# Four attention walks over a graph: gathers of node rows in groups that wait for the landing of the group ahead

## The chip, the cores and the metric

The kernel runs on one core of one Trainium2 chip, as one program of 80381 instructions. The metric is the device time of one execution in microseconds (us); less is better. The engines meant below are TensorE (PE, matrix products), VectorE (DVE), ScalarE (ACT), GpSimd (POOL) and SyncE (SP); each works through its own list of instructions in order, and they meet only at semaphores, counters that an instruction or a transfer raises and that another instruction waits for. Transfers run on 16 DMA engines.

## The reference

The reference is a network of four layer pairs over 3125 nodes of 256 numbers and 50000 edges. Each pair is a graph attention and a mixture of experts:

```
x = x + L0_gnn(layernorm(x), edges)      # graph attention
x = x + L0_ffn(layernorm(x))             # mixture of experts
x = x + L1_gnn(...); x = x + L1_ffn(...)
x = x + L2_gnn(...); x = x + L2_ffn(...) # L2_gnn is two attentions, one after the other
x = x + L3_gnn(...); x = x + L3_ffn(...) # L3_gnn has edge attributes, another form of attention

# one attention of L0, L1 and L2:
h      = x @ W                                        # 8 heads of 32, or 1 of 256
e      = leaky_relu(a_src[src] + a_dst[dst], 0.2)     # one logit per edge and head
alpha  = softmax of e over the edges with the same dst
out[d] = sum over edges with dst = d of alpha * h[src]
```

So each attention needs, for every edge, the row of `h` of the edge's source node. Sources are random; the edges are sorted by destination.

## The kernel before

The edges are laid out, sorted by destination, as 416 tiles of 128 edges, such that no tile crosses a block of 128 destination nodes. Places left over at the end of the layout are padding, with source index 0. `K.src_t` holds the source index of every edge, one column per tile.

`gat_edges` is one attention's pass over all edges, here called a walk. It is called four times, for L0, L1 and twice for L2, and the tiles in the trace are named `l0_edges`, `l1_edges` (both shown as `l_edges`), `l2a_edges` and `l2b_edges`. A walk goes over 26 chunks (`NCK`) of 16 tiles (`CK`), and each chunk has four groups (`NG4`) of four tiles (`GR`).

What GpSimd does in a walk is issue gathers and nothing else: for each tile one indirect transfer at L780 that fetches 128 rows of `h_rows` (264 numbers of 4 bytes, 1056 bytes a row) into a slot of `stage`, which has room for three chunks (`SL`). From the fourth chunk on, a group first waits until the slot is free: for `msg_built` (VectorE has used up the group that lay there) and, by group, `lg_turned`, `ends_placed` or `inits_made`. Each transfer raises the semaphore `gathered` of its slot by 16 when it has landed; so a chunk that has landed whole has raised it by 256.

The reader is VectorE. In `logits` (L831 to L839) it sums the expanded destination terms into `ad` (L834), waits until the whole chunk has been gathered (L835), and adds `ad` to the source terms in `stage` (`z`, L837). Then come maxima per segment (`tile_ends`, `tile_tops`, `edge_maxima`) and exponents; in `weigh` (L899) VectorE multiplies the rows of a group with the weights into `msg`; TensorE sums them by destination with a one-hot matrix (L1087), and VectorE adds the sums to `acc` (L918). All of this is laid out by hand so that chunk c is summed while the logits of chunk c + 1 are made; a chunk's `logits` come before most of the sums of the chunk ahead, in VectorE's order. The chunks 0 to 23 run in loops on VectorE (six chunks a turn), ScalarE and TensorE (two chunks a turn); GpSimd's list is written out in full.

SyncE moves three other things per chunk, 512 KB each: `rel_b` (L801, each edge's place in its block, needed for the one-hot matrices), `ea` (L809, edge attributes for the last layer, whose product with a weight is made on the side in these walks), and `e_rows` (L796, storing that product). Each waits for a step of VectorE, TensorE or ScalarE.

A semaphore given back by one phase is cleared before it is used again; `clear_semaphores` (L106) clears the whole range five times in the program.

Of the kernel before, what the change touches and what calls it, by code (L numbers as in the profile page):

```python
# [48 lines left out]
CK = 16  # L49
NCK = STEPS // CK  # L50
GR = 4
# [656 lines left out]
def gat_edges(nc, K, name, h_rows, adp, acc, loops, part):  # L708
# [3 lines left out]
    NG4 = CK // GR  # L712
    SUM0 = 16
    SL, PER = 3, 6
    assert (NCK - 2) % PER == 0 and PER % SL == 0 and PER % 2 == 0
    with Phase(nc, name) as ph:
# [14 lines left out]
        f = ph.sb("f", [HEADS, 1])  # L731
# [24 lines left out]
        ps_init, ps_f = ps_w[:, 2 * P + 2 * CK:2 * P + 2 * CK + 2], ps_w[:, 2 * P + 2 * CK + 2:]  # L756

        rel_in = [ph.sem(f"rel_in{m}") for m in range(2)]
        gathered = [ph.sem(f"gathered{m}") for m in range(SL)]
        (cleared, hotT_built, expanded, lg_made, lg_turned, ends_made, ends_placed, topc_made, tops_spread, f_made, diag_made, f_placed,  # L760
         inits_made, maxed, max_turned, x_made, p_made, scaled, hot_near, hot_built, msg_built, w_placed, summed, added, dv) = (
            ph.sem(s) for s in ("cleared", "hotT_built", "expanded", "lg_made", "lg_turned", "ends_made", "ends_placed", "topc_made", "tops_spread",
# [3 lines left out]
        with nc.Block() as block:  # L766
            @block.gpsimd
            def _(pool):
                for c in range(NCK):
                    for g in range(NG4):  # L770
                        if c >= SL:
                            pool.wait_ge(msg_built, NG4 * (c - SL) + g + 1)
                            if g == 1:
                                pool.wait_ge(lg_turned, c - SL + 2)
                            elif g == 2:
                                pool.wait_ge(ends_placed, c - SL + 2)
                            elif g == 3:
                                pool.wait_ge(inits_made, c - SL + 2)
                        for u in range(g * GR, (g + 1) * GR):
                            nc.gpsimd.indirect_dma_start(out=stage[:, c % SL, u, :], out_offset=None, in_=h_rows,  # L780
                                                         in_offset=bass.IndirectOffsetOnAxis(ap=K.src_t[:, c * CK + u:c * CK + u + 1], axis=0)).then_inc(gathered[c % SL], 16)

            @block.sync
            def _(sp):
# [35 lines left out]
            def _(dve):  # L820
# [10 lines left out]
                def logits(c, j, i):  # L831
                    m = i % 2
                    dve.wait_ge(expanded, c + 1)
                    nc.vector.tensor_reduce(ad[:], ps_ad[:].rearrange("p k j h -> p k h j"), AX.X, ALU.add).then_inc(dv, 1)  # L834
                    dve.wait_ge(gathered[i % SL], j * (PER // SL * 16 * CK) + (i // SL * 16 * CK + 16 * CK))  # L835
                    dve.wait_ge(dv, c * STEP + 1)
                    nc.vector.tensor_tensor(z[:], stage[:, i % SL, :, HW:RW], ad[:], ALU.add).then_inc(dv, 1)  # L837
                    dve.wait_ge(dv, c * STEP + 2)
                    nc.vector.scalar_tensor_tensor(lg[:, m], z[:], 0.2, z[:], ALU.mult, ALU.max).then_inc(lg_made, 1)  # L839
# [82 lines left out]
                def chunk(c, j, i, after):  # L922
                    weigh(c, i, 0)
                    blks = block_ids(nc, mybir.EngineType.DVE, K, c)
                    rescale(c, blks[0])
                    if after >= 1:
                        logits(c + 1, j, i + 1)
                    for g, step in enumerate((tile_ends, tile_tops, edge_maxima)):
                        weigh(c, i, g + 1)
                        if after >= 1:  # L930
                            step(c + 1, i + 1, adds(c, g, blks))
                        else:
                            for u in range(GR):
                                adds(c, g, blks)(u)
                    if after >= 1:
                        exponents(c + 1, i + 1)
                    if after >= 2:
                        nodes_hot(c + 2, j, i + 2)
                    for u in range(GR):
                        adds(c, GR - 1, blks)(u)  # L940
# [4 lines left out]
                dve.sem_inc(added, GR)  # L945
                nodes_hot(0, 0, 0)
                logits(0, 0, 0)
                for step in (tile_ends, tile_tops, edge_maxima):
                    step(0, 0, lambda u: None)
# [562 lines left out]
def gat_layer(nc, K, name, w_view, att, att_heads, eps, bias, part, relu=False):  # L1512
    with Phase(nc, name + "_attn") as keep:
        heads = Heads(nc, keep, name, False)
        gat_nodes(nc, K, name, heads, w_view, att, att_heads, K.x)
        acc = keep.sb("acc", [P, NT + 1, HW])
        gat_edges(nc, K, name + "_edges", heads.rows, heads.adp, acc, False, part)
        finish_gat(nc, K, name + "_fin", acc, eps, bias, K.x, relu)


def gat_pair(nc, K, name, w_views, atts, att_heads, eps, biases, parts):
    with Phase(nc, name + "_attn") as keep:
        a, b = (Heads(nc, keep, name + s, True) for s in "ab")
        gat_nodes(nc, K, name + "a", a, w_views[0], atts[0], att_heads[0], K.x)
        with Phase(nc, name + "a_sums") as sums:
            acc = sums.sb("acc", [P, NT + 1, MWL])
            gat_edges(nc, K, name + "a_edges", a.rows, a.adp, acc, True, parts[0])
            mid = sums.sb("mid", [P, NT, D])
            finish_gat(nc, K, name + "a_fin", acc, eps, biases[0], mid, False, False, a.rows, a.own)
            gat_nodes(nc, K, name + "b", b, w_views[1], atts[1], att_heads[1], mid, False)  # L1530
        acc = keep.sb("acc", [P, NT + 1, MWL])
        gat_edges(nc, K, name + "b_edges", b.rows, b.adp, acc, True, parts[1])
        finish_gat(nc, K, name + "b_fin", acc, eps, biases[1], K.x, False, True, b.rows, b.own)
# [1725 lines left out]
```

## Time and profile before

| | |
|---|---|
| median of 3 runs | 6340.42 us (6330.71 to 14270.59) |
| the profiled execution | 6332.49 us, span 6330.7 us |
| mean granted TensorE clock | 0.864 of full speed |
| busy share of the span | PE 73%, DVE 61%, POOL 47%, ACT 37% |
| the four walks' gathers (L780) | 1664, 1611.6 us of GpSimd |

How to read the profile: the span is the time from the first to the last instruction. A row of the list of groups has a line of the kernel, an engine, an operation, the tile written and those read, the count, then the busy time in all and the mean in ns, then the idle time of the engine just before these instructions and what ended most of it. "issue" means that the engine waited for nothing that the profile shows, POOLq and the like are an engine's instruction queue. GpSimd's busy time for a gather is the time in which it issues the transfer, not that of the transfer. The share of busy time is an average over stages with different limits; the walks are four stages of some 530 us, and the chain of work that ended last lies in the last layer, outside of them.

### The profile page before, as it was taken

The page shows a single profiled execution, that of the slowest core. Times are in us where ns is not written, and L with a number is a line of the kernel's source. Part 1 is how long each engine was busy: PE and PEld are TensorE (multiplying, and loading weights), DVE is VectorE, ACT ScalarE, POOL GpSimd, SP SyncE. Part 2 cuts the span into 40 slices and gives each one's busy share as a digit, 9 for nine tenths or more (in the row PEclk, how much of TensorE's full clock was granted, in tenths as well). Part 3 has the DMA queues.
Part 4 walks back from the last instruction along what each step waited for, and adds up shares of the span by engine and source line. Part 5 has one row for each costly group of instructions (what it writes and reads, how often), then busy time and mean ns, then how long its engine had stood idle before and what let it go on. Part 6 is the DMA issues. An engine that isn't in the chain of part 4 may idle for free. (4 is left out here: it accounts for less than half of the span.)

```text
span 6330.7 us, 80381 instructions
## 1 busy us (share of the span) xinstructions
PE 4621.4 (73%) x19379; PEld 3214.7 (51%) x19380; DVE 3879.0 (61%) x8350; ACT 2370.3 (37%) x5733; POOL 3004.0 (47%) x2942
## 2 busy tenths in 40 slices
PE   0688659638875768866786588879975555487999
PEld 0455436425554645544554444447863333366776
DVE  4587733357875358775877688861148887793111
ACT  0354412125552145533554355542202222472333
POOL 1577532447770067755775477740007776350000
PEclk9899859869997889987998699989996675796999
DMA  4465423235660056644655122210019999461000
GB/s 121 148 189 182 122 70 127 89 110 180 189 177 19 4 167 181 188 126 148 190 179 147 31 35 35 35 25 7 7 66 387 380 381 310 141 211 11 15 10 25
DMA packets 563286, 817.76 MB, mean 129 GB/s; under 512 B 108537, under 2 KB 441943, under 8 KB 562791
## 3 DMA queue, kind: packets, MB, share of 16 engines
q0 software_dynamic: 141088, 377.21, 21.0%
q1 hardware_dynamic: 397914, 425.15, 20.8%
q10 hardware_dynamic: 23952, 11.93, 0.7%
q8 instruction: 93, 1.52, 0.1%
q14 instruction: 239, 1.95, 0.1%
HBM read 656.93 MB, written 157.49 MB: 129 GB/s over the span
## 5 line engine op out<-in xcount | busy, mean ns | idle before, releaser
L780 POOL DMA_INDIRECT l_edges_stage<-l_h_rows,src_t x832 | 806.1, 969 | 355.1 <-issue 248.4
L2517 POOL DMA_INDIRECT l_edge_kv<-l_kv_rows,src_t x416 | 473.0, 1137 | 664.9 <-POOLq L2425 533.5
L2939 POOL DMA_INDIRECT l_gate_edges_srow<-l_gate_src_rows,l_gate_edges_idx x512 | 487.1, 951 | 221.8 <-issue 155.8
L1087 PE MATMUL l_edges_ps_sum<-l_edges_msg,l_edges_hot 128*128 128x264 f32 x1664 | 515.3, 441 | 97.4 <-DVE l_attn_acc L918 54.4
L2570 PE MATMUL l_edge_ps_q<-l_q_q,l_edge_hot 128*128 x832 | 348.9, 592 | 284.2 <-ACT l_edge_hot L2558 284.1
L3075 PE MATMUL l_gate_edges_ps<-l_gate_edges_wide,l_gate_edges_hot_lo 128*128 128x500 f32 x1024 | 449.8, 593 | 82.3 <-DVE l_gate_edges_wide L3001 82.3
L780 POOL DMA_INDIRECT l2a_edges_stage<-l2a_h_rows,src_t x416 | 403.3, 970 | 177.9 <-issue 123.1
L780 POOL DMA_INDIRECT l2b_edges_stage<-l2b_h_rows,src_t x416 | 402.2, 967 | 168.7 <-issue 123.1
L2570 PEld LDWEIGHTS l_edge_ps_q<-l_q_q,l_edge_hot 128*128 128x128 f32 x832 | 235.5, 296 | 397.3 <-issue 349.4
L1087 PEld LDWEIGHTS l_edges_ps_sum<-l_edges_msg,l_edges_hot 128*128 128x128 f32 x1664 | 297.0, 206 | 255.8 <-DVE l_attn_acc L918 170.7
L918 DVE TENSOR_TENSOR l_attn_acc<-l_attn_acc,l_edges_ps_sum 128x264 f32 x832 | 349.8, 420 | 80.6 <-DVE l_attn_acc L918 34.1
L2698 DVE SCALAR_TENSOR_TENSOR x<-l_experts_psb,l3f_g,x 128x256 f32<-128x256 f32 x200 | 96.7, 484 | 434.4 <-PE l_experts_psb L2729 434.4
L3075 PEld LDWEIGHTS l_gate_edges_ps<-l_gate_edges_wide,l_gate_edges_hot_lo 128*128 128x128 f32 x1024 | 191.5, 192 | 300.7 <-issue 267.1
L2767 ACT ACTIVATE l_experts_hT<-l_experts_psa,l_experts_sc_pair 128x320 f32<-128x320 f32 x320 | 195.3, 611 | 355.4 <-PE l_experts_psa L2720 334.9
L3001 DVE TENSOR_TENSOR l_gate_edges_wide<-l_gate_edges_hot_hi,l_gate_edges_val 128x500 f32<-128x500 f32 x512 | 305.3, 668 | 2.2
L1087 PE MATMUL l2a_edges_ps_sum<-l2a_edges_msg,l2a_edges_hot 128*128 128x272 f32 x832 | 260.1, 444 | 53.9 <-DVE l2a_sums_acc L918 23.8
L1087 PE MATMUL l2b_edges_ps_sum<-l2b_edges_msg,l2b_edges_hot 128*128 128x272 f32 x832 | 259.8, 444 | 53.2 <-DVE l_attn_acc L918 25.1
L899 DVE TENSOR_TENSOR l_edges_msg<-l_edges_stage,l_edges_ps_p 128x1056 f32<-128x1056 f32 x208 | 259.4, 1247 | 28.5 <-issue 27.6
L1045 PE MATMUL l_edges_ps_e<-l_edges_we,l_edges_eaT 128*128 128x256 f32 x768 | 209.8, 420 | 79.9 <-issue 79.9
L965 ACT ACTIVATE l_edges_hot<-col,nrel_t 128x128 f32<-128x128 f32 x832 | 263.9, 388 | 0.0
L1887 PE MATMUL l_experts_psb<-l_experts_w,l_experts_hT 128*128 128x256 f32 x1200 | 263.6, 379 | 0.0
L1925 ACT ACTIVATE l_experts_hT<-l_experts_psa,l_experts_b 128x320 f32<-128x320 f32 x240 | 124.9, 522 | 369.9 <-PE l_experts_psa L1877 369.9
(799 smaller groups left out, 10570.9 us busy)
## 6 DMA issues: line engine op xcount, KB each, us to landing
l_edge_e<-e_rows SPq DMA_DIRECT2D x416, 128.0 KB, 6.5
l_val_rows<-l_edge_vj SPq DMA_DIRECT2D x104, 512.0 KB, 10.3
l_agg_stage<-l_val_rows SPq DMA_DIRECT2D x52, 1024.0 KB, 5.6
l_edges_rel_b<-rel_rows SPq DMA_DIRECT2D x52, 512.0 KB
l_edges_ea<-in_edge_attr SPq DMA_DIRECT2D x48, 512.0 KB, 5.0
e_rows<-l_edges_e_s SPq DMA_DIRECT2D x48, 512.0 KB, 5.9
l_experts_w<-in_L_ffn_w SPq DMA_DIRECT2D x32, 512.0 KB, 5.0
l_gate_edges_lo_b<-l_gate_edges_lo_rows SPq DMA_DIRECT2D x64, 256.0 KB, 3.3
```

The lines of the kernel that those rows point to most:

```text
L780: nc.gpsimd.indirect_dma_start(out=stage[:, c % SL, u, :], out_offset=None, in_=h_rows, in_offset=bass.IndirectOffsetOnAxis(ap=K.src_t[:, ...
L899: nc.vector.tensor_tensor(msg[:, g % 2, :, 0:HW].rearrange("p u (h c) -> p u h c", c=HC), stage[:, i % SL, g * GR:(g + 1) * GR, 0:HW].rear ...
L918: nc.vector.tensor_tensor(to, to, ps_sum[u][:], ALU.add).then_inc(added, 1)
L965: ins = nc.scalar.activation(hot[:, g, u, :], K.col[:], ACT.Abs, bias=K.nrel_t[:, bass.ds(t, 1)])
L1045: last = nc.tensor.matmul(ps_e[0:n, u * D:(u + 1) * D], eaT[:, u, k, 0:n], we[:, k, :], start=(k == 0), stop=(k == DC - 1))
L1087: nc.tensor.matmul(ps_sum[u][:], hot[:, g, u, :], msg[:, g % 2, u, :], start=True, stop=True).then_inc(summed, 1)
L1887: last = nc.tensor.matmul(psb[(v * GT + t) % 2][:], hT[:, v % 2, f, t * P:(t + 1) * P], w2_s[:, a, f, :], start=(f == 0), stop=(f == FC - 1))
L2517: nc.gpsimd.indirect_dma_start(out=kv[:, m, u, :], out_offset=None, in_=kv_rows, in_offset=bass.IndirectOffsetOnAxis(ap=K.src_t[:, n * EB ...
L2570: last = nc.tensor.matmul(ps_q[2 * s + u // 2][:, u % 2, :], hot[:, s, u * P:(u + 1) * P], q[:, bass.ds(ids[n % 4 * EB + u], 1), :].rearra ...
L2939: nc.gpsimd.indirect_dma_start(out=srow[:, n % 4, u, :], out_offset=None, in_=src_rows, in_offset=bass.IndirectOffsetOnAxis(ap=idx[:, n * ...
L3001: nc.vector.tensor_tensor(wide[:, s, u], bcast(hot_hi[:, n % 3, u, :], GV), val[s][:, u, :].unsqueeze(1).to_broadcast([P, NT, GV]), ALU.mu ...
L3075: nc.tensor.matmul(flat, hot_lo[:, n % 2, u, :], wide[:, n % 2, u].rearrange("p t f -> p (t f)"), start=False, stop=False).then_inc(summed, 1)
```

## The change

Two things in `gat_edges`. The semaphore `gathered`, one per slot of `stage`, becomes one per slot and group (three by four). And from the second group of a walk on, GpSimd waits, ahead of the waits for a free slot, until the group that it issued just before has landed whole: 16 for each of its four gathers, times the uses of that slot so far. VectorE's wait for a whole chunk becomes four waits, one per group.

```diff
@@ -756,7 +756,7 @@
-        gathered = [ph.sem(f"gathered{m}") for m in range(SL)]
+        gathered = [[ph.sem(f"gathered{m}_{g}") for g in range(NG4)] for m in range(SL)]
@@ -768,6 +768,9 @@
             def _(pool):
                 for c in range(NCK):
                     for g in range(NG4):
+                        if c or g:
+                            past, at = divmod(c * NG4 + g - 1, NG4)
+                            pool.wait_ge(gathered[past % SL][at], 16 * GR * (past // SL + 1))
                         if c >= SL:
                             pool.wait_ge(msg_built, NG4 * (c - SL) + g + 1)
@@ -778,7 +781,7 @@
                         for u in range(g * GR, (g + 1) * GR):
                             nc.gpsimd.indirect_dma_start(out=stage[:, c % SL, u, :], out_offset=None, in_=h_rows,
-                                                         in_offset=bass.IndirectOffsetOnAxis(ap=K.src_t[:, c * CK + u:c * CK + u + 1], axis=0)).then_inc(gathered[c % SL], 16)
+                                                         in_offset=bass.IndirectOffsetOnAxis(ap=K.src_t[:, c * CK + u:c * CK + u + 1], axis=0)).then_inc(gathered[c % SL][g], 16)
@@ -832,7 +835,8 @@
                     dve.wait_ge(expanded, c + 1)
                     nc.vector.tensor_reduce(ad[:], ps_ad[:].rearrange("p k j h -> p k h j"), AX.X, ALU.add).then_inc(dv, 1)
-                    dve.wait_ge(gathered[i % SL], j * (PER // SL * 16 * CK) + (i // SL * 16 * CK + 16 * CK))
+                    for g in range(NG4):
+                        dve.wait_ge(gathered[i % SL][g], j * (PER // SL * 16 * GR) + (i // SL * 16 * GR + 16 * GR))
                     dve.wait_ge(dv, c * STEP + 1)
                     nc.vector.tensor_tensor(z[:], stage[:, i % SL, :, HW:RW], ad[:], ALU.add).then_inc(dv, 1)
```

## Rows read from the trace of the kernel before

**Rows 1.** The page's list of costliest groups, the gathers of the walks.

```profile
L780 POOL DMA_INDIRECT l_edges_stage<-l_h_rows,src_t x832 | 806.1, 969 | 355.1 <-issue 248.4
...
L780 POOL DMA_INDIRECT l2a_edges_stage<-l2a_h_rows,src_t x416 | 403.3, 970 | 177.9 <-issue 123.1
L780 POOL DMA_INDIRECT l2b_edges_stage<-l2b_h_rows,src_t x416 | 402.2, 967 | 168.7 <-issue 123.1
```

**Rows 2.** Busy time by stretch: the four walks, from first to last gather.

```profile
core 0: us, PE busy (x) PEld busy (x) DVE busy (x) ACT busy (x) POOL busy (x), PEclk, DMA share, GB/s
202.72:732.69 529.97, 414.62 (x2024) 279.80 (x2025) 405.32 (x934) 253.78 (x640) 403.48 (x416) 0.91 0.61 183
...
2895.34:3424.08 528.74, 410.22 (x2017) 273.00 (x2018) 413.39 (x959) 264.86 (x734) 402.24 (x416) 0.93 0.61 182
sum 2117.47, PE 1651.90 PEld 1108.92 DVE 1635.87 ACT 1037.86 POOL 1611.50; mean PE 412.98 PEld 277.23 DVE 408.97 ACT 259.46 POOL 402.87
```

**Rows 3.** Line L780: what ended GpSimd's idle time (us, times).

```profile
  issue: 494.7, 1623
...
  DVE l_edges_msg L899: 4.6, 15
```

**Rows 4.** GpSimd in order of time: start, length, idle time before.

```profile
222.00 0.96 POOL L780 DMA_INDIRECT l_edges_stage<-l_h_rows,src_t  x1 [0.31 <-issue]
223.26 0.96 POOL L780 DMA_INDIRECT l_edges_stage<-l_h_rows,src_t  x1 [0.30 <-issue]
...
731.73 0.95 POOL L780 DMA_INDIRECT l_edges_stage<-l_h_rows,src_t  x1 [0.31 <-issue]
...
1566.59 1.05 POOL L780 DMA_INDIRECT l_edges_stage<-l_h_rows,src_t  x1 [0.30 <-issue]
...
2347.64 0.95 POOL L780 DMA_INDIRECT l2a_edges_stage<-l2a_h_rows,src_t  x1 [0.30 <-issue]
```

**Rows 5.** VectorE in order of time, the logit sums at L837.

```profile
224.83 0.29 DVE L837 TENSOR_TENSOR l_edges_z<-l_edges_stage,l_edges_ad 128x128 f32<-128x128 f32 x1 [9.22 <-DMA l_edges_stage<-l_h_rows,src_t]
...
371.11 0.29 DVE L837 TENSOR_TENSOR l_edges_z<-l_edges_stage,l_edges_ad 128x128 f32<-128x128 f32 x1
...
411.28 0.29 DVE L837 TENSOR_TENSOR l_edges_z<-l_edges_stage,l_edges_ad 128x128 f32<-128x128 f32 x1 [0.18 <-DMA l_edges_stage<-l_h_rows,src_t]
...
741.55 0.29 DVE L837 TENSOR_TENSOR l_edges_z<-l_edges_stage,l_edges_ad 128x128 f32<-128x128 f32 x1 [8.53 <-DMA l_edges_stage<-l_h_rows,src_t]
...
1573.03 0.29 DVE L837 TENSOR_TENSOR l_edges_z<-l_edges_stage,l_edges_ad 128x128 f32<-128x128 f32 x1 [1.83 <-DMA l_edges_stage<-l_h_rows,src_t]
...
2350.62 0.29 DVE L837 TENSOR_TENSOR l2a_edges_z<-l2a_edges_stage,l2a_edges_ad 128x128 f32<-128x128 f32 x1 [2.30 <-DMA l2a_edges_stage<-l2a_h_rows,src_t]
```

**Rows 6.** VectorE, then GpSimd in order of time: a gather behind a real wait.

```profile
3561.99 0.43 DVE L2948 TENSOR_SCALAR l_gate_edges_idx<-l_gate_edges_e_f 128x512 uint32<-128x512 f32 x1
...
3562.69 0.98 POOL L2939 DMA_INDIRECT l_gate_edges_srow<-l_gate_src_rows,l_gate_edges_idx  x1 [66.05 <-DVE l_gate_edges_idx L2948]
```

**Rows 7.** SyncE in order of time: one chunk's three issues in the third walk.

```profile
2340.49 0.37 SPq L809 DMA_DIRECT2D l2a_edges_ea<-in_edge_attr  x1
2340.91 0.51 SPq L796 DMA_DIRECT2D e_rows<-l2a_edges_e_s  x1
2341.46 0.50 SPq L801 DMA_DIRECT2D l2a_edges_rel_b<-rel_rows  x1
```

**Rows 8.** Busy time by stretch: beside SyncE's transfers, between them, a walk's end.

```profile
2343.00:2350.00 7.00, 5.04 (x35) 3.66 (x34) 4.69 (x10) 3.15 (x10) 5.33 (x6) 1.00 0.97 344
702.00:712.00 10.00, 9.19 (x55) 6.20 (x53) 8.82 (x23) 3.85 (x10) 7.56 (x9) 1.00 0.38 101
...
725.00:730.00 5.00, 4.19 (x19) 2.59 (x18) 4.40 (x14) 0.87 (x2) 3.78 (x5) 1.00 0.87 84
```

**Rows 9.** Lines L2298, then L2939 (gathers elsewhere): from issue to landing.

```profile
DMA to landing us min/median/max: 2.7/2.8/8.4
...
DMA to landing us min/median/max: 2.3/2.4/4.7
```

**Rows 10.** Line L111, the clearing of semaphores: ns min/median/max, first and last start.

```profile
L111 POOLq EVENT_SEMAPHORE_RANGE_CLEAR  x5: 180/889/889, 150.4 to 4619.0; - x5
```

## Prediction

> **What bounds the kernel now.** I began with the page's list of costliest groups. The gathers of the attention walks at L780 stand there three times, 1664 gathers in all, about 0.97 us of GpSimd each, and the idle time before them is nearly all put down to "issue", that is, to nothing that another engine did [rows 1]. The busy table over each walk's gathers then says what a walk is: 416 gathers fill 528.7 to 530.0 us, the four walks together 2117.5 us, a third of the span [rows 2]. VectorE is busy for some 409 us of each of these stretches, so it is close behind, but not full.
>
> The view of line L780 settles who paces whom. Of the 1664 gaps in front of a gather, 1623 are issue gaps of 494.7 / 1623 = 0.30 us. The semaphore wait on VectorE's product of the stage buffer (`msg_built`) is named in 15 gaps of the first two walks, for 4.6 us together, which is again 0.30 each: the wait was satisfied before GpSimd came to it [rows 3]. So GpSimd never stands still for a free stage slot. It issues one gather every 0.96 + 0.30 = 1.26 us, 20.2 us per chunk of 16, from a walk's first to its last [rows 4]. VectorE, where it hardly waits (0.18 us is the wait at the end of this stretch), takes (411.28 - 371.11) / 2 = 20.1 us per chunk [rows 5]. The two run at nearly one pace; GpSimd, with no wait to take up a delay, has no slack at all. The logit sum at L837 is the first reader of a gathered chunk, and it is there that VectorE waits, for the landing.
>
> **The change, part by part.**
>
> *The wait.* In each walk 103 of the 104 groups now wait until the group ahead has landed. What stands behind this wait in GpSimd's order is all the rest of the walk's gathers and nothing else; who waits for those is VectorE's L837, and through it the whole chunk. A group's cost today is four slots of 1.26 us. With the wait it is the same four issues, then the time from the end of the fourth issue to its landing (call it L), then the restart. The restart is bought already: where GpSimd really waited for a semaphore ahead of a gather, VectorE's instruction ended at 3561.99 + 0.43 = 3562.42 and the gather began at 3562.69, 0.27 us later, as long as the ordinary gap of 0.30 [rows 6]. So each wait adds L and nothing more.
>
> *The size of L.* The trace has no landing time for these gathers, since they share a count, but L837 waits for a chunk's last gather, and so shows it. Lightest: the 16th gather of the first walk ends at 222.00 + 0.96 = 222.96, L837 starts at 224.83: 1.87 us [rows 4, 5]. Once per chunk SyncE issues three transfers of 512 KB within 1 us [rows 7], and for some 7 us after that the DMA engines are full (share 0.97 at 344 GB/s, against 0.38 at 101 GB/s between such bursts) [rows 8]. Beside a burst VectorE truly waited until 2350.62 - 2348.59 = 2.03 us after the issue in one chunk, and until 1573.03 - 1567.64 = 5.39 us in another [rows 4, 5]. Bounds for L: below, 2.7 - 0.95 = 1.75 us from the fastest landing of the 1 KB-row gather at L2298, and 2.3 - 0.95 = 1.35 from the much smaller rows of L2939 [rows 9]; above, 5.39. I take 1.87 for three groups of a chunk, because their rows have the same shape and a quiet DMA, and for the one group that meets the burst the middle of 2.03 and 5.39, 3.71. A group's mean L is (3 x 1.87 + 3.71) / 4 = 2.33 us. A burst of 7 us is about as long as a new group (5.04 + 2.33 = 7.37), so that one landing per chunk falls into it is the natural count.
>
> The Trainium skill, page "DMA: Bandwidth & Descriptors", section "Anatomy of one DMA — SWDGE (gpsimd) path", fits a GpSimd-issued transfer by 2.0 us plus its bytes over 436 GB/s, 2.31 us for one of these gathers; counted from the start of the issue that would leave 1.35 us behind it and give an estimate of 6332 + 4 x 101 x 1.35 = 6880 us. The trace differs: 1.87 is the shortest that L837 shows [rows 5].
>
> *The end of a walk.* From about 720 us the DMA engines are 0.87 busy while moving only 84 GB/s [rows 8]; the last tiles are padding, whose source index is 0 throughout, so one row is read again and again. At 84 GB/s a gather of 128 x 1056 bytes takes 1.61 us, more than its issue slot, and the last one (issued until 731.73 + 0.95 = 732.68) is waited for until 741.55, 8.9 us, already today [rows 4, 5]. The last three groups, from 731.73 - 11 x 1.26 = 717.9 on, need 23.7 us to VectorE's restart now. With the wait each needs 0.96 + 4 x 1.61 + about 0.9 + 0.3 = 8.7 us, 26.1 together: +2.4, and not three times 2.33, because the backlog is paid today.
>
> *The separate counts.* VectorE waits on four semaphores in place of one, three of them long satisfied, 104 times; even at a full 0.30 us each (GpSimd's gap as a bound) that is 0.9 us per chunk. It lies beside the GpSimd wait: with a chunk every 29.5 us VectorE has some 9 us to spare. If that cover were gone it would cost 104 x 0.9 = 94 us. The nine further semaphores per walk meet the range clear, 0.889 us each and five in the kernel [rows 10]: nothing. Stage slots free earlier than they are wanted, so the old waits on `msg_built`, `lg_turned`, `ends_placed` and `inits_made` stay satisfied. SyncE's transfers wait on VectorE, TensorE and ScalarE steps of the chunk and follow the slower pace. No engine but GpSimd issues anything more.
>
> *The sum.* Per walk 101 x 2.33 + 2.4 = 237.7 us; four walks 951 us. Against the profiled execution's 6332.5 us (span 6330.7) this is 7283 us. The profiled time lies 8 us under the median of the runs shown, 6340.4, and 2 above their fastest, so I leave it there.
>
> **Rivals.**
>
> *All landings at the floor.* The slower pace thins the traffic, the burst falls while GpSimd issues and not while it waits, and every L is 1.75 to 1.87: 6332 + 4 x (101 x 1.87 + 2.4) = 7097, or 7049 with 1.75. For it: the 2.03 us beside a burst. Against: 5.39. The skill's same page, section "Latency and other measured facts", has HBM access at 0.2 us on average and 2 us under high load, so that a lighter load shortens a transfer's fixed part; it points to this side, and the spread from 1.87 to 5.39 agrees [rows 4, 5]. Chance 0.22.
>
> *Bursts that hit two groups.* With VectorE waiting for each chunk, the three transfers drift apart and touch two landings: L = (2 x 1.87 + 3.71 + 5.39) / 4 = 3.21, so 6332 + 4 x (101 x 3.21 + 2.4) = 7638. For it: many dependencies gate SyncE's three transfers separately. Against: they are issued within 1 us now [rows 7]. Chance 0.14.
>
> *Not slower.* GpSimd would have to arrive at each group's wait after the landing, that is, be held by a full stage buffer for at least L per group. It decides from the point where VectorE's chunk exceeds 4 x (5.04 + 2.33) = 29.5 us; the rows have it at 20.1 [rows 5]. If so, the time is 6332 us. All gaps are issue gaps [rows 3], so 0.01.
>
> *Faster.* The only gain in reach is that issues are no longer stretched: the groups' means exceed 0.954 by some 0.015 us, about 25 us over 1664 gathers [rows 1], which a landing of 0.02 us or more per group undoes. Chance 0.01. That the wait does nothing is excluded by its value: 64 per group and use of the slot is exactly the group's own increments.
>
> **How the numbers follow.** The forecast, 7283 us, has 0.62. The range takes in the floor rival down to 1.75 us without the tail (6332 + 707 = 7039) and goes up to a mean L of about 3.0, part of the way to the second rival (6332 + 4 x (101 x 3.0 + 2.4) = 7554): 7040 to 7550, with about 0.15 outside. Two per cent, about what a measurement of this kernel can tell from no change, is 127 us. Slower by more than that 0.98, within it 0.01, faster 0.01.
>
> **What would show it.** In the new profile a walk's 416 gathers should take about 760 us in place of 529, one gap of about 2.6 us (L plus 0.30) ahead of every fourth gather, put down to the DMA of the stage buffer, and 0.30 us ahead of the other three. VectorE should wait some 9 us at L837 in each chunk, and the walks' busy times in us should hardly change. Stages outside the walks should keep their length. The forecast is wrong if the gaps ahead of every fourth gather are put down to VectorE, if a walk stays near 530 us, or if the mean gap lies outside 2.0 to 3.3 us.

## The result and the profile after

The changed kernel takes 7189.45 us (median of 8 runs, 7178.52 to 7205.69) against 6332.93 us before: a ratio of 1.1353, 95% interval 1.134 to 1.1366. The forecast was 7283 us, range 7040 to 7550. The profiled execution takes 7193.2 us, 860.7 more than the one of before.

First the busy table over the four walks, from the first to the last gather, which answers to [rows 2]; the first two figures of a row are the stretch and its length:

```profile
200.14:950.34 750.20, 455.96 (x2030) 317.49 (x2030) 408.35 (x934) 260.34 (x651) 401.59 (x416) 0.79 0.44 130
1576.42:2334.93 758.51, 452.43 (x2030) 313.31 (x2030) 408.02 (x934) 260.14 (x651) 399.24 (x416) 0.79 0.44 129
2685.06:3430.46 745.40, 468.35 (x2030) 320.73 (x2030) 417.51 (x959) 274.51 (x750) 402.10 (x416) 0.79 0.44 131
3544.38:4291.53 747.15, 466.99 (x2024) 318.29 (x2024) 417.80 (x959) 272.57 (x747) 400.81 (x416) 0.79 0.44 130
sum 3001.26, PE 1843.73 PEld 1269.82 DVE 1651.69 ACT 1067.57 POOL 1603.73; mean PE 460.93 PEld 317.46 DVE 412.92 ACT 266.89 POOL 400.93
```

The walks grow by 3001.3 - 2117.5 = 883.8 us. GpSimd's own busy time hardly changes (1603.7 against 1611.5), so the growth is idle time. Counted on to each walk's last logit sum, the four stretches are 2151.8 us before and 3017.5 after, 865.8 more; all stretches outside them are 4178.9 before and 4173.9 after, 5.0 less. TensorE's mean granted clock in the walks falls from between 0.91 and 0.93 of full speed to 0.79, and its busy time there grows from 1651.9 to 1843.7 us; GpSimd's gaps, below, end with landings and not with TensorE.

Line L783 (L780 before) says what ended GpSimd's idle time, as [rows 3] did (us, times):

```profile
  DMA l_edges_stage<-l_h_rows,src_t: 476.7, 188
  issue: 380.3, 1248
  DMA l2b_edges_stage<-l2b_h_rows,src_t: 221.7, 89
  DMA l2a_edges_stage<-l2a_h_rows,src_t: 220.9, 90
  POOLq L593: 195.8, 4
  PE l_edges_ps_w L1067: 35.7, 17
  PE l2b_edges_ps_w L1067: 29.6, 14
  PE l2a_edges_ps_w L1067: 27.3, 13
  DVE l_edges_msg L903: 5.3, 1
```

Without POOLq (the start of a walk) there are 1248 gaps of 0.30 us and 412 others, as many as the change makes waits, of 1017.2 us in all: 2.47 us each, 2.17 more than a plain gap. The 44 put down to TensorE have the length of a quiet gap (92.6 us together, 2.1 each). They too end with a landing: in all 412 the gather starts 0.26 us after the last increment of the semaphore of the group ahead, as the trace records it. In order of time, a quiet group border and one beside SyncE's transfers, first GpSimd, then SyncE:

```profile
429.57 0.96 POOL L783 DMA_INDIRECT l_edges_stage<-l_h_rows,src_t  x1 [0.30 <-issue]
432.63 0.95 POOL L783 DMA_INDIRECT l_edges_stage<-l_h_rows,src_t  x1 [2.10 <-DMA l_edges_stage<-l_h_rows,src_t]
433.89 0.96 POOL L783 DMA_INDIRECT l_edges_stage<-l_h_rows,src_t  x1 [0.30 <-issue]
...
443.28 0.96 POOL L783 DMA_INDIRECT l_edges_stage<-l_h_rows,src_t  x1 [0.30 <-issue]
447.65 0.96 POOL L783 DMA_INDIRECT l_edges_stage<-l_h_rows,src_t  x1 [3.41 <-DMA l_edges_stage<-l_h_rows,src_t]
```

```profile
444.10 0.37 SPq L812 DMA_DIRECT2D l_edges_ea<-in_edge_attr  x1
444.52 0.51 SPq L799 DMA_DIRECT2D e_rows<-l_edges_e_s  x1
445.07 0.50 SPq L804 DMA_DIRECT2D l_edges_rel_b<-rel_rows  x1
```

A quiet gap is 2.10 us: by the semaphore's record the group has landed 1.84 us after its last issue ended, and the gather starts 0.26 us later. As 0.30 us stood there anyway, a quiet wait adds 1.80 us. VectorE now waits at every logit sum, 9 us on average ((486.5 + 225.0 + 220.8) / 104 by its line L841).

### The profile page after: what moved, and what is told of

It reads as the page before. It is cut to its first block and busy times, and to the rows that moved or that the text cites. A ratio compares the mean times of both kernels' runs of the same rounds, so it can differ in the third digit from the quotient of the medians.

```text
span 7191.4 us, 80673 instructions
## 1 busy us (share of the span) xinstructions
PE 4798.5 (67%) x19379; PEld 3366.0 (47%) x19380; DVE 3888.5 (54%) x8350; ACT 2379.2 (33%) x5733; POOL 2996.2 (42%) x2942
## 5 line engine op out<-in xcount | busy, mean ns | idle before, releaser
L783 POOL DMA_INDIRECT l_edges_stage<-l_h_rows,src_t x832 | 800.8, 963 | 809.9 <-DMA l_edges_stage<-l_h_rows,src_t 476.7
L1091 PE MATMUL l_edges_ps_sum<-l_edges_msg,l_edges_hot 128*128 128x264 f32 x1664 | 550.5, 471 | 84.9 <-DVE l_attn_acc L922 44.0
L783 POOL DMA_INDIRECT l2a_edges_stage<-l2a_h_rows,src_t x416 | 402.1, 967 | 394.6 <-DMA l2a_edges_stage<-l2a_h_rows,src_t 220.9
L783 POOL DMA_INDIRECT l2b_edges_stage<-l2b_h_rows,src_t x416 | 400.8, 963 | 388.8 <-DMA l2b_edges_stage<-l2b_h_rows,src_t 221.7
L1091 PEld LDWEIGHTS l_edges_ps_sum<-l_edges_msg,l_edges_hot 128*128 128x128 f32 x1664 | 343.2, 227 | 231.5 <-DVE l_attn_acc L922 121.6
L1091 PE MATMUL l2b_edges_ps_sum<-l2b_edges_msg,l2b_edges_hot 128*128 128x272 f32 x832 | 287.7, 489 | 59.1 <-DVE l2b_edges_msg L903 26.6
L1091 PE MATMUL l2a_edges_ps_sum<-l2a_edges_msg,l2a_edges_hot 128*128 128x272 f32 x832 | 290.3, 493 | 47.6 <-DVE l2a_sums_acc L922 22.3
L1063 PE MATMUL l_edges_ps_w<-ident,l_edges_lg 128*128 128x128 f32 x52 | 24.5, 471 | 436.3 <-DVE l_edges_lg L843 436.2
L841 DVE TENSOR_TENSOR l_edges_z<-l_edges_stage,l_edges_ad 128x128 f32<-128x128 f32 x52 | 18.5, 355 | 486.5 <-DMA l_edges_stage<-l_h_rows,src_t 486.5
```

The costliest lines, as they stand in the source:

```text
L1091: nc.tensor.matmul(ps_sum[u][:], hot[:, g, u, :], msg[:, g % 2, u, :], start=True, stop=True).then_inc(summed, 1)
```

## The experiments

**e1: the counts without the wait.** The three lines of GpSimd's new wait are left out.

> The changed kernel without GpSimd's wait for the preceding group; the twelve counts per walk and VectorE's four waits per chunk stay. Theory 1 (all of the increase is the landing that GpSimd now waits out): the time of before, 6333 us within 0.3%, and a walk's 416 gathers in 529 us. Rival (part of the increase is the counts and VectorE's extra waits, since VectorE's own pace of 20.1 us per chunk is as good as GpSimd's): 3 waits of up to 0.3 us in 104 chunks, up to 6427 us, and VectorE's wait at the logit sum shrinks.

Measured: 6330.53 us against 6329.6, ratio 1.0, interval 0.999 to 1.001; the first walk's gathers take 530.6 us. The counts and VectorE's extra waits cost nothing; all of the increase is in GpSimd's wait.

**e2: two groups in flight.**

```diff
-                        if c or g:
-                            past, at = divmod(c * NG4 + g - 1, NG4)
+                        if c or g >= 2:
+                            past, at = divmod(c * NG4 + g - 2, NG4)
```

> The changed kernel, but a group waits for the group before the preceding one, so two groups may be in flight. Theory 1: a landing comes 1.8 to 5.2 us after a group's last issue, the next group's issues last 5.04 us, so nearly every wait is satisfied when GpSimd reaches it: 6333 to 6350 us, gaps of 0.30 us ahead of nearly every group. Rival (a wait of GpSimd on a transfer's count costs by itself, 0.3 us or more for each of 408): 6455 us or more. Rival (what costs is that the transfers are held to a bounded depth): well above 6400 us.

Measured: 6347.15 us, ratio 1.0028 (1.0017 to 1.0038). Almost as many waits as in the changed kernel (408 against 412), and 18 us in place of 857. Line L783:

```profile
  issue: 482.1, 1582
...
  DMA l_edges_stage<-l_h_rows,src_t: 19.4, 23
  DMA l2b_edges_stage<-l2b_h_rows,src_t: 10.2, 14
...
  DMA l2a_edges_stage<-l2a_h_rows,src_t: 5.5, 10
```

Only 47 gaps are still put to a landing, 35.1 us together. So a wait that is satisfied costs nothing, and what costs is a landing with nothing issued beside it.

**e3 and e4: half as many waits, and twice as many.** e3 waits ahead of the first and third group of a chunk, for both groups ahead (two counts); e4 ahead of every second gather, on the count per slot.

```diff
 e3
+                        if (c or g) and g % 2 == 0:
...
+                            for part in (at - 1, at):
+                                pool.wait_ge(gathered[past % SL][part], 16 * GR * (past // SL + 1))
 e4, inside the loop over u, behind the waits for a free slot
+                            if u % 2 == 0 and (c or u):
+                                past, end = (c, u) if u else (c - 1, CK)
+                                pool.wait_ge(gathered[past % SL], 16 * CK * (past // SL) + 16 * end)
```

> The changed kernel with the wait ahead of every second group, 51 waits per walk in place of 103. Theory 1: cost goes with the number of waits, each its landing of 1.80 us, plus a burst of SyncE's transfers once per chunk: 6333 + 4 x 51 x 1.80 = 6700 us to 6333 + 4 x 51 x 2.17 = 6776 us. Rival (the walk has moved to another bound, VectorE's chain or SyncE's transfers, and the waits no longer decide): near 7190 us.

> A wait ahead of every second gather, 207 per walk, on the old counts per slot (with one pair in flight a full count is exact). Theory 1: 6333 + 4 x 207 x 1.80 = 7823 us to 6333 + 4 x 207 x 2.17 = 8130 us, nearer the lower end, since SyncE's burst still comes once per chunk. Rival (the landing itself shrinks when only two gathers are in flight, because a group's four landings queue behind each other): below 7700 us.

Measured: e3 6842.5 us (ratio 1.0813, 1.0795 to 1.0831), e4 8256.18 us (1.3048, 1.3026 to 1.307). The cost goes with the number of waits, and neither rival holds, but both lie above the forecast: 512.9 / 204 = 2.51 us a wait in e3, 1926.6 / 828 = 2.33 in e4, against 857 / 412 = 2.08 in the changed kernel. GpSimd in e4 shows why:

```profile
503.30 0.96 POOL L783 DMA_INDIRECT l_edges_stage<-l_h_rows,src_t  x1 [2.10 <-DMA l_edges_stage<-l_h_rows,src_t]
504.56 0.96 POOL L783 DMA_INDIRECT l_edges_stage<-l_h_rows,src_t  x1 [0.30 <-issue]
508.12 0.96 POOL L783 DMA_INDIRECT l_edges_stage<-l_h_rows,src_t  x1 [2.61 <-DMA l_edges_stage<-l_h_rows,src_t]
509.39 0.95 POOL L783 DMA_INDIRECT l_edges_stage<-l_h_rows,src_t  x1 [0.30 <-issue]
512.48 0.95 POOL L783 DMA_INDIRECT l_edges_stage<-l_h_rows,src_t  x1 [2.14 <-DMA l_edges_stage<-l_h_rows,src_t]
513.74 0.96 POOL L783 DMA_INDIRECT l_edges_stage<-l_h_rows,src_t  x1 [0.30 <-issue]
517.36 0.96 POOL L783 DMA_INDIRECT l_edges_stage<-l_h_rows,src_t  x1 [2.66 <-DMA l_edges_stage<-l_h_rows,src_t]
```

Gaps of 2.1 and of 2.6 us alternate. The long ones stand where a group begins, with satisfied slot waits ahead of the landing wait; the short ones where that wait stands alone. In e3, which waits for two counts of which the second is late, the quiet gaps are 2.6 us throughout. My count of a wait (its landing and nothing more) lacks a term, which e6 takes by itself.

**e6: the landing wait behind the slot waits.** The three lines of the change are moved down, just ahead of the loop over u.

> The changed kernel with one thing moved: the wait for the landing stands behind the waits for a free slot, not ahead of them. Theory 2 (formed on the runs so far: a gap is 2.1 us where the wait that is late stands alone or first, and 2.6 us where satisfied waits stand ahead of it): 92 waits per walk with 0.5 us more, 7189 + 4 x 92 x 0.5 = 7373 us. Rival (the 0.5 us of the earlier runs came from counts that several groups share, or from two late counts): 7189 us.

Measured: 7545.4 us (ratio 1.1927, 1.191 to 1.1945), 356 more than the changed kernel. The order of the waits is worth 5% here. GpSimd's first gathers of four groups in a row, the fourth of one chunk and three of the next, then SyncE's three transfers ahead of the last of them:

```profile
446.89 0.95 POOL L783 DMA_INDIRECT l_edges_stage<-l_h_rows,src_t  x1 [2.60 <-DMA l_edges_stage<-l_h_rows,src_t]
...
454.25 0.96 POOL L783 DMA_INDIRECT l_edges_stage<-l_h_rows,src_t  x1 [2.62 <-DMA l_edges_stage<-l_h_rows,src_t]
...
461.62 0.96 POOL L783 DMA_INDIRECT l_edges_stage<-l_h_rows,src_t  x1 [2.64 <-DMA l_edges_stage<-l_h_rows,src_t]
...
473.00 0.95 POOL L783 DMA_INDIRECT l_edges_stage<-l_h_rows,src_t  x1 [6.64 <-DMA l_edges_stage<-l_h_rows,src_t]
```

```profile
465.32 0.37 SPq L812 DMA_DIRECT2D l_edges_ea<-in_edge_attr  x1
465.74 0.51 SPq L799 DMA_DIRECT2D e_rows<-l_edges_e_s  x1
466.29 0.51 SPq L804 DMA_DIRECT2D l_edges_rel_b<-rel_rows  x1
```

The gaps ahead of the other three groups are 2.6 us when quiet, as theory 2 has it; in a walk's first three chunks, where no slot wait exists, quiet ones are 2.1. The trace's instruction records show where the 0.5 us lies. Of the waits written ahead of a gather, the gather itself carries the first, and a semaphore instruction of its own, ahead of it, carries the others. In the changed kernel the gather carries the late wait and starts 0.26 us after the landing. In e6, from the fourth chunk on, the semaphore instruction carries it: the gather starts 0.72 us after that instruction has ended, 0.77 us or more after the landing. Why that restart takes longer is not shown.

Theory 2 makes 4 x 92 x 0.5 = 184 us of the 356. The rest is the gap ahead of the third group: from the fourth chunk on it is 5.4 us on average, 2.9 in the changed kernel, and 4 x 23 x (5.4 - 2.9 - 0.5) = 184 us. (The two make 368; the walks grew by 352, as the fourth group's gap grew by 0.2 us only and GpSimd's busy time fell by 12 us, against some 20 us of longer gaps ahead of second gathers.)

In the chunk above, SyncE's first transfer starts 1.0 us before the group's last gather ends (465.40 + 0.95 = 466.35); in the changed kernel's rows above it starts 0.1 us before that end (444.10 against 444.24). The landing, by the semaphore's record, takes 5.85 us in place of 3.15. The landings that the third groups of the chunks 3 to 23 wait for give one curve for both kernels (84 each; the mean landing, and how many, by when the first of the three transfers starts):

| start against the last gather's end | changed kernel | e6 |
|---|---|---|
| 0.1 us or more after it | 1.9 us (34) | none |
| 0.2 before to 0.1 after | 2.6 (33) | 2.9 (6) |
| 0.2 to 0.5 before | 3.4 (9) | 3.4 (7) |
| 0.5 to 1.0 before | 4.4 (3) | 4.4 (28) |
| 1.0 to 1.5 before | 5.1 (5) | 5.2 (28) |
| over 1.5 before | none | 6.0 (15) |

So e6's longer landings come from the burst starting earlier against the landing.

**e7 and e8: two of SyncE's three transfers cut to 8 KB,** in the changed kernel (e7) and in e6 (e8). Both leave out most of the edge attributes and of their stored products.

```diff
+                        if c < 2:
+                            sp.dma_start(ea[:, c % 2], ...)
+                        else:
+                            sp.dma_start(ea[:, c % 2, 0, 0:16], ...[:, 0, 0:16]).then_inc(ea_in[c % 2], 16)
...
+                    if c >= 0:
+                        frm, to = frm[:, 0, 0:16], to[:, 0, 0:16]
```

> The changed kernel with SyncE's loads of edge attributes (from a walk's third chunk on) and its stores of their products cut to 8 KB each, so that of a chunk's three 512 KB transfers one is left. The rows that are not stored are filled with zeros at the program's start, which takes time of its own, so only the walks are read, not the total. Theory 1 (the waits over 2.1 us are landings that meet SyncE's burst): the mean gap ahead of the third group falls from 2.9 us towards 2.2 and a walk's gathers from 750 us to about 720. Rival (the landings of 3 to 5 us have another cause): 750 us.

> The two edits of e6 and e7 together: the landing wait behind the slot waits, and SyncE's two edge-attribute transfers per chunk cut to 8 KB (zeros fill the rows that are not stored, so only the walks are read). In e6 the gap ahead of the third group was 5.3 us, and 2.6 to 2.8 ahead of the others. Theory 1 (the third group's landing meets SyncE's burst in nearly every chunk): all four gaps near 2.6 us, a walk's gathers in about 530 + 92 x 2.3 + 11 x 1.8 = 761 us plus some 8 at its end. Rival (the slot wait of the third group, on the placed segment ends, is what is late there): 5.3 us stays and the walk takes some 830 us.

Measured, one execution each (7170.4 and 7447.7 us, with the zeros' time in them), in e7 the walks' gathers:

```profile
269.25:996.77 727.52, 441.26 (x2030) 306.64 (x2030) 406.36 (x934) 260.49 (x651) 400.96 (x416) 0.79 0.37 102
...
sum 2908.17, PE 1786.65 PEld 1233.38 DVE 1646.17 ACT 1067.48 POOL 1604.43; mean PE 446.66 PEld 308.34 DVE 411.54 ACT 266.87 POOL 401.11
```

727.5 us in place of 750.2, in all four 3001.3 - 2908.2 = 93 us less, and the mean gap ahead of the first walk's third groups falls from 2.91 to 2.35 us. The expectation, 2.2 and some 720 us, was a little too low, but the two transfers make most of the long landings: 93 us of the 4 x 33 that lie above quiet gaps in the changed kernel. In e8 the first walk takes 795.6 us against 845.3 in e6, and the third group's gap falls from 5.3 to 3.5 us, with the others between 2.6 and 2.7 on average. The walk is at neither 769 nor 830: two transfers make 1.8 of the 2.7 us above a quiet gap. The third transfer was not taken out by itself, but e8's trace speaks for it: the third group's landing is 1.96 us on average where that transfer starts 0.3 to 1 us after the last gather's end (24 landings), and 3.4 us where it starts 0.2 to 0.5 us before it (21).

**e5: the padding spread over the nodes,** in the kernel before.

```diff
-                nc.gpsimd.memset(spare[:, 0, :], 0)
+                nc.gpsimd.iota(spare[:, 0, :], [[0, 2], [1, (EPAD - N_EDGES) // 4]], base=0, channel_multiplier=1400)
```

> The kernel before with the padding's source indices counting up through the nodes in place of 0. Theory (the DMA engines are slow at a walk's end because all padding reads one row): the last gather lands some 2 us after its issue in place of 8.5 to 8.9, VectorE's last logit sum comes 6 to 7 us earlier in each of four walks, and the DMA share near a walk's end falls from 0.87 to about 0.4: 6333 - 26 = 6307 us. Rival (the end is slow for another reason, as SyncE's last transfers or VectorE's loop exit): 6333 us and 8.5 us as before.

Measured: 6293.99 us against 6328.93, ratio 0.9946 (0.9934 to 0.9958), 0.5% faster than the kernel before. The busy table near the first walk's end, then VectorE's last logit sum, answer to [rows 8] and [rows 5]:

```profile
725.00:730.00 5.00, 3.79 (x31) 2.92 (x31) 4.32 (x9) 1.42 (x5) 3.78 (x5) 1.00 0.40 111
```

```profile
733.73 0.29 DVE L837 TENSOR_TENSOR l_edges_z<-l_edges_stage,l_edges_ad 128x128 f32<-128x128 f32 x1 [3.03 <-DMA l_edges_stage<-l_h_rows,src_t]
```

The DMA share falls from 0.87 at 84 GB/s to 0.40 at 111, and the wait ends 2.8 us after the last issue in place of 8.9. By the semaphore's record the last gather of the four walks now lands 2.8, 1.8, 2.3 and 1.8 us after its issue, so the repeated row was the cause. The four walks give back 2151.8 - 2135.7 = 16 us, less than forecast, because in the last two VectorE was itself behind (its last sum came 4.0 and 7.5 us after the issue). Some 13 us more come from the last layer, which gathers by the same indices: its longest landing falls from 13.7 to 7.5 us, and the time from its last gather to VectorE's last use of gathered rows from 25.9 to 14.5 us. The other 6 us were not traced to a cause.

## Why the prediction came out as it did

*What bounds the walks.* Right: GpSimd's issue chain has no slack, so that every microsecond put into it lengthens the walk. e1 and e2 show it from both sides.

*One landing per wait, and a restart for nothing.* Right for this order of waits: 2.10 us in the quiet case, of which 0.30 was there, with a restart of 0.26 us in all 412 gaps (0.27 in [rows 6]). It is no general price: with satisfied waits ahead of the late one, e6 has 2.6. The gather in [rows 6] carries a single wait and could not show that; the prediction did not ask in which place the wait stands, and was lucky that the change puts it first.

*The size of L.* This is the term that was too large, 2.33 us; behind the first 101 waits of a walk the mean is 2.12. The quiet part was nearly right: 1.80 us added in place of 1.87. (1.87 is not the shortest that L837 shows in the profile before; the fourth walk has one of 1.83.) The larger part is the burst: I charged one landing per chunk with 3.71 - 1.87 = 1.84 us more, 46 us a walk; measured, all that lies above a quiet gap is 33 us a walk, 1.3 us per chunk. The middle of two sightings was a guess, and that it came out this near was in part luck: by the table under e6, the same transfers lengthen a landing by nothing or by over 3 us, by when they start, and no row of the kernel before gives that start for the changed one. The second rival's 3.21 us a wait was not reached even in e6, where the mean is 2.97 with the longer restart in it. 101 x 2.12 = 214 us a walk stands against 235.

*A walk's end.* Right in kind: the landing backlog was paid before, and the last landing takes 4.2 us after the issue in place of 8.9, while the last two waits of the first walk cost 3.7 and 4.9 us beyond a plain gap. The term had a slip in it: 0.96 + 4 x 1.61 + 0.9 + 0.3 is 8.6 and not 8.7, so that it should have read +2.1. Measured from the first of the last twelve gathers to VectorE's last logit sum, the first walk's end takes 27.6 us in place of 23.7, and the four walks' ends 4.0 us more each: the term was too small, 2.4 for 4.0. Against it, the gathers themselves take (1611.5 - 1603.7) / 4 = 2.0 us a walk less to issue; the prediction had seen that gain, of at most 25 us in all, and left it out of the sum. That the padding is the cause of the slow end was argued then, and e5 shows it.

*The counts* cost nothing, as forecast (e1), and VectorE's wait of 9 us per chunk is the one that was expected. Nothing outside the walks lengthened.

*The sum.* Per walk 214 + 4 - 2 = 216 us; 4 x 216.4 - 5 = 861 us against 951. The profiled 7193 lies half way between the forecast, 90 us above it, and the floor rival (7097), 96 below, which had no burst, 4 x 33 us, and a quiet landing that was a little long. The mechanism is the forecast's, with a burst term that is there; but its sum overshot by nearly as much as the rival's fell short.

The fit of the Trainium skill, page "DMA: Bandwidth & Descriptors", section "Anatomy of one DMA — SWDGE (gpsimd) path", gives an estimate of 2.31 us for one of these gathers, which the prediction counted from the start of its issue; the trace has 0.96 + 1.84 = 2.80 us when quiet. The prediction's sum by that estimate, 6880 us, lies 313 us below the profiled time.

## What to carry to other kernels

Ahead of a wait on a transfer, ask how much issue work stands between that transfer and the wait: with one group of issues (5.0 us) between, nearly the same number of waits cost 18 us, with none 857. If the number of transfers in flight must be bounded, wait for the group before last, so that the landing passes while the next group is issued. Where several waits stand ahead of one GpSimd gather, write the one that is really late first (e6). Give padding indices that are spread out (e5).

## What the runs showed of the hardware

A gather of 128 rows of 1056 bytes lands 1.84 us after its issue has ended when no large transfer meets it, and up to 6.7 us after it beside three transfers of 512 KB (e6, first walk, a gap of 7.45 us). How long depends on when those start: 1.9 us on average where the first starts 0.1 us or more after the end of its issue, 5.1 to 5.2 us where it starts 1.0 to 1.5 us before that end. The same late wait makes a quiet GpSimd gap of 2.1 us alone or as the first of several and of 2.6 us as the last of several (e3, e4, e6); the gather starts 0.26 us after the landing if it carries the wait itself, and 0.72 us after a separate semaphore instruction that carried it. Satisfied waits ahead of a gather that need not wait add nothing to its gap of 0.30. Gathers that read one row over and over keep the DMA engines 0.87 busy at 84 GB/s, against 0.40 at 111 GB/s for spread rows.
